# Slot table of a routed expert layer: one-hot masks column by column, on VectorE alone

### What does this kernel compute?

```python
eidx = exp_idx.T.reshape(-1)                 # 2 x 4096 choices
oh = jax.nn.one_hot(eidx, E, dtype=jnp.int32)
pos = jnp.sum((jnp.cumsum(oh, axis=0) - oh) * oh, axis=-1)
keep = pos < capacity                        # 1229 rows per expert
buf = buf.at[eidx, pos_c].add(jnp.where(keep[:, None], xk, 0.0))
h = jax.nn.gelu(jnp.einsum('ecd,edf->ecf', buf, W1) + b1[:, None, :], approximate=True)
ye = jnp.einsum('ecf,efd->ecd', h, W2) + b2[:, None, :]
gathered = ye[eidx, pos_c] * (gv * keep)[:, None]
```

### What was edited?

Each column of the masks is now a contiguous run. VectorE makes all of them: per column one compare for `lof`, and for each of the two tables one instruction that compares with `col` and scales the outcome. `lof` and `col` become float32 and are read as per-partition scalars. The parts of ScalarE and GpSimd, and the tiles `oheq` and `jp1`, go away; TensorE waits for three instructions per column, in blocks of 8 columns as before.

```diff
-        iob = sb("iob", [P, P, JC], BF16)
+        iob = sb("iob", [P, P], BF16)
...
-        lof = sb("lof", [P, J], BF16, sr)
-        col = sb("col", [P, J], BF16, sr)
-
-        ohlo = sb("ohlo", [P, J // JC, P, JC], BF16, sr)
-        oheq = sb("oheq", [P, J // JC, NC, JC], BF16, sr)
-        ohcp = sb("ohcp", [P, J // JC, 2, NC, JC], BF16, sr)
+        lof = sb("lof", [P, J], F32, sr)
+        col = sb("col", [P, J], F32, sr)
+
+        ohlo = sb("ohlo", [P, J, P], BF16, sr)
+        ohcp = sb("ohcp", [P, J, 2, NC], BF16, sr)
...
-            for n in range(0, J // JC, 2):
-                js = slice(n * JC, n * JC + JC)
-                pool.wait_ge(s_oh, 2 * n + 1)
-                pool.tensor_tensor(ohcp[:, n, 1], oheq[:, n], jp1[:, js].unsqueeze(1).broadcast_to([P, NC, JC]),
-                                   ALU.mult).then_inc(s_ohj, 1)
...
-            act.activation(iob[:], io[:].unsqueeze(2).broadcast_to([P, P, JC]), ACT.Copy).then_inc(s_iob, 1)
+            act.activation(iob[:], io[:], ACT.Copy).then_inc(s_iob, 1)
...
-            for n in range(J // JC):
-                act.wait_ge(s_oh, 2 * n + 1)
-                act.activation(ohcp[:, n, 0], oheq[:, n], ACT.Copy, scale=pcol[:, 0:1]).then_inc(s_ohp, 1)
...
             for n in range(J // JC):
-                pe.wait_ge(s_oh, 2 * n + 2)
-                pe.wait_ge(s_ohp, n + 1)
-                pe.wait_ge(s_ohj if n % 2 == 0 else s_ohj1, n // 2 + 1)
-                for j in range(JC):
-                    mm = pe.matmul(psum[:, 2, 0:2 * NC], ohlo[:, n, :, j],
-                                   ohcp[:, n, :, :, j].rearrange("p a c -> p (a c)"),
-                                   start=(n == 0 and j == 0), stop=(n == J // JC - 1 and j == JC - 1))
+                pe.wait_ge(s_oh, 3 * JC * (n + 1))
+                for j in range(n * JC, (n + 1) * JC):
+                    mm = pe.matmul(psum[:, 2, 0:2 * NC], ohlo[:, j, :],
+                                   ohcp[:, j, :, :].rearrange("p a c -> p (a c)"),
+                                   start=(j == 0), stop=(j == J - 1))
...
-            for n in range(J // JC):
-                js = slice(n * JC, n * JC + JC)
-                v.tensor_tensor(oheq[:, n], iob[:, 0:NC, :], col[:, js].unsqueeze(1).broadcast_to([P, NC, JC]),
-                                ALU.is_equal).then_inc(s_oh, 1)
-                v.tensor_tensor(ohlo[:, n], iob[:], lof[:, js].unsqueeze(1).broadcast_to([P, P, JC]),
-                                ALU.is_equal).then_inc(s_oh, 1)
-                if n % 2 == 1:
-                    v.wait_ge(s_oh, 2 * n + 1)
-                    v.tensor_tensor(ohcp[:, n, 1], oheq[:, n], jp1[:, js].unsqueeze(1).broadcast_to([P, NC, JC]),
-                                    ALU.mult).then_inc(s_ohj1, 1)
+            for j in range(J):
+                v.tensor_scalar(ohlo[:, j, :], iob[:], lof[:, j:j + 1], None, ALU.is_equal).then_inc(s_oh, 1)
+                v.tensor_scalar(ohcp[:, j, 0, :], iob[:, 0:NC], col[:, j:j + 1], pcol[:, 0:1], ALU.is_equal,
+                                ALU.mult).then_inc(s_oh, 1)
+                v.tensor_scalar(ohcp[:, j, 1, :], iob[:, 0:NC], col[:, j:j + 1], float(j + 1), ALU.is_equal,
+                                ALU.mult).then_inc(s_oh, 1)
```

More of the change, by code:

```diff
@@ L98, in adaln_block @@
         xg = sb("xg", [P, ET, DR])
-        taken = P * JC // 2 + 3 * TILES * E + 7 * TILES + J * E // 2 + 7 * NC + ET * DR
+        taken = P // 2 + 3 * TILES * E + 7 * TILES + J * E // 2 + 7 * NC + ET * DR
         sb("rest_of_x", [P, TILES * D - taken])
@@ L125, in adaln_block @@
         pcol = sb("pcol", [P, 1])
-        jp1 = sb("jp1", [P, J], BF16)
         before = sb("before", [P, P], BF16)
@@ L273, in adaln_block @@
             "mod_parts", "routing_constants", "logit_delta", "chosen_experts", "tile_sums", "y_tile_cleared"))
-        (s_rv, s_exp, s_cnt, s_oh, s_ohp, s_ohj, s_slots, s_idx) = (sem(n) for n in (
-            "routing_steps", "exp_delta", "counts_psum", "onehots", "onehots_p", "onehots_j", "slots_psum",
-            "index_tables"))
+        (s_rv, s_exp, s_cnt, s_oh, s_slots, s_idx) = (sem(n) for n in (
+            "routing_steps", "exp_delta", "counts_psum", "onehots", "slots_psum", "index_tables"))
         s_iob = sem("column_numbers")
-        s_ohj1 = sem("onehots_j_odd")
         s_warm = sem("gelu_table_loaded")
@@ L503, in routing_constants @@
                 pool.tensor_scalar(erank[:], io[:, 0:E], -1.0, float(E), ALU.mult, ALU.add).then_inc(s_rc, 1)
-                pool.tensor_scalar(jp1[:], io[:, 0:J], 1.0, 0.0, ALU.add, ALU.add).then_inc(s_rc, 1)
-                pool.wait_ge(s_rc, 13)
+                pool.wait_ge(s_rc, 12)
             def scale_wo(b):
@@ L730, in _ @@
             sweep(act, step)
-            act.wait_ge(s_rc, 13)
-            act.activation(iob[:], io[:].unsqueeze(2).broadcast_to([P, P, JC]), ACT.Copy).then_inc(s_iob, 1)
+            act.wait_ge(s_rc, 12)
+            act.activation(iob[:], io[:], ACT.Copy).then_inc(s_iob, 1)
             act.wait_ge(s_dl, 1)
             act.activation(rm["ex"][:], rm["dl"][:], ACT.Exp).then_inc(s_exp, 1)
-            for n in range(J // JC):
-                act.wait_ge(s_oh, 2 * n + 1)
-                act.activation(ohcp[:, n, 0], oheq[:, n], ACT.Copy, scale=pcol[:, 0:1]).then_inc(s_ohp, 1)
             act.activation(warm[:], ident[:, 0:1], ACT.Gelu_apprx_tanh).then_inc(s_warm, 1)
@@ L920, in _ @@
             pe.wait_ge(s_ohd, 4)
-            pe.wait_ge(s_rc, 13)
+            pe.wait_ge(s_rc, 12)
             ohf = OH[:].rearrange("p j e -> p (j e)")
@@ L1087, in select @@
                 T = ts.stop - ts.start
-                v.wait_ge(s_rc, 13)
+                v.wait_ge(s_rc, 12)
                 v.wait_ge(s_lgs, ts.stop // TG)
```

### What does the profiler show before the change?

The page is one execution under the profiler, slowest core; times in us unless marked ns, Lnnn a source line. Parts: engine busy times, 40 slices in busy tenths (PEclk is TensorE's granted clock), DMA queues, the critical chain, the costliest instruction groups (busy, mean ns, idle before and its releaser), DMA issues.

```text
span 677.1 us, 14682 instructions
## 1 busy us (share of the span) xinstructions
PE 604.6 (89%) x4470; PEld 576.5 (85%) x4471; DVE 479.6 (71%) x1206; ACT 290.1 (43%) x548; POOL 404.9 (60%) x478
## 2 busy tenths in 40 slices
PE   4877888888858988999999969999979999999995
PEld 2667788888846578999999969999979999999994
DVE  2775777777768637589688748778747876868663
ACT  4346566666451414255255316345315442435420
POOL 5278877877858251366565656755745754546444
PEclk9898999999956589999999999999998999999999
DMA  7469122122120035255444644644743635534333
GB/s 252 134 207 328 55 86 93 48 91 93 66 93 1 2 104 177 48 140 151 71 128 111 120 126 90 135 90 115 152 124 62 163 72 122 132 58 91 63 39 41
DMA packets 54275, 72.33 MB, mean 107 GB/s; under 512 B 9048, under 2 KB 45788, under 8 KB 53984
## 3 DMA queue, kind: packets, MB, share of 16 engines
q0 software_dynamic: 17488, 31.16, 24.2%
q1 hardware_dynamic: 35920, 39.16, 17.5%
q10 hardware_dynamic: 832, 1.58, 0.7%
HBM read 47.84 MB, written 24.04 MB: 106 GB/s over the span
## 4 chain that ended last, share of the span: by engine, by line
PE 65%; POOL 9%; issue 9%; DVE 8%; DMA 4%; ACT 3%; DVEq 1%; POOLq 0%; ACTq 0%; SPq 0%
PE psum L307 18%; PE psum L308 18%; PE psum L309 18%; PE psum L947 3%; PE psum L932 3%; DMA xg<-token_rows,gcur 2%; PE psum L831 2%; POOL rs_xy L357 2%; DMA wraw<-attn_wT 1%; PE psum L916 1%; DVE st_y L332 1%; ACT z L677 1%; ACT yn L718 1%; POOL xg L596 1%; DVE ysb L1143 1%
## 5 line engine op out<-in xcount | busy, mean ns | idle before, releaser
L596 POOL DMA_INDIRECT xg<-token_rows,gcur x80 | 98.9, 1236 | 135.0 <-DVE yb L1286 79.9
L614 POOL DMA_INDIRECT out<-yb,scur x77 | 128.5, 1669 | 53.3 <-issue 22.3
L307 PE MATMUL psum<-W2hi,ghi 128*128 128x256 f32 (+1 forms) x536 | 151.8, 283 | 0.0
L309 PE MATMUL psum<-W2hi,glo 128*128 128x256 f32 (+1 forms) x536 | 151.6, 283 | 0.0
L308 PE MATMUL psum<-W2lo,ghi 128*128 128x256 f32 (+1 forms) x536 | 151.6, 283 | 0.0
L760 ACT ACTIVATE g<-psum,b1c 128x256 f32<-128x256 f32 (+2 forms) x232 | 118.8, 517 | 66.3 <-PE psum L309 47.6
L307 PE MATMUL psum<-hThi,W1hi 128*128 128x256 f32 (+2 forms) x464 | 142.4, 307 | 1.7 <-DVE hTlo L1264 1.7
L308 PE MATMUL psum<-hTlo,W1hi 128*128 128x256 f32 (+2 forms) x464 | 139.8, 301 | 0.0
L309 PE MATMUL psum<-hThi,W1lo 128*128 128x256 f32 (+2 forms) x464 | 139.8, 301 | 0.0
L1297 DVE TENSOR_TENSOR glo<-g,ghi 128x256 fp32r<-128x256 f32 (+2 forms) x232 | 111.2, 479 | 8.0
L309 PEld LDWEIGHTS psum<-W2hi,glo 128*128 128x128 f32 (+1 forms) x536 | 102.0, 190 | 0.0
(11 more groups left out here) (179 smaller groups left out, 1078.1 us busy)
## 6 DMA issues: line engine op xcount, KB each, us to landing
W1raw<-w SPq DMA_DIRECT2D x8, 1024.0 KB, 5.3
W2raw<-w SPq DMA_DIRECT2D x8, 1024.0 KB, 6.3
X<-x SPq DMA_DIRECT2D x16, 256.0 KB, 3.5
token_rows<-GB SPq DMA_DIRECT2D x16, 256.0 KB, 2.7
out<-x SPq DMA_DIRECT2D x16, 256.0 KB, 2.3
token_rows<-h SPq DMA_DIRECT2D x16, 256.0 KB, 2.5
out<-zeros SPq DMA_DIRECT2D x1, 1280.0 KB, 6.8
xg<-token_rows,gcur POOLq DMA_INDIRECT x80, 3.6
```

Source lines behind the costliest of these rows:

```text
L307: eng.matmul(dst, lh, rh, start=(i == 0), stop=False)
L309: mm = eng.matmul(dst, ll, rh, start=False, stop=(i == n - 1))
L596: pool.indirect_dma_start(out=xg[:, t, :], out_offset=None, in_=rows_dram, in_offset=bass.IndirectOffsetOnAxis(ap=gcur[:, t:t + 1].bitcast ...
L614: pool.indirect_dma_start(out=out, out_offset=bass.IndirectOffsetOnAxis(ap=scur[:, t:t + 1].bitcast(U32), axis=0), in_=yb[:, t, :], in_off ...
```

### How long did it take before?

| | |
|---|---|
| time, median of 3 runs | 680.03 us (679.42 to 681.04) |
| profiled execution, its own time | 678.8 us |
| its span in the trace | 677.1 us |
| mean granted TensorE clock | 0.95 |
| busy: TensorE matmul, VectorE, ScalarE, GpSimd | 89%, 71%, 43%, 60% |

### Did it help?

Slower: a run takes 2.2% more time than it did.

The changed kernel takes 695.82 us (median of 4 runs, 693.0 to 698.08) where the kernel before takes 680.53 us beside it. The ratio is 1.0215, with a 95% interval of 1.0163 to 1.0267: slower by 15 us, above the predicted range. The interval lies wholly above 1; whether the loss is over 2% it leaves open.

What follows compares the result with a forecast made beforehand. VectorE's masks were to bound the slot matmuls: 64 columns at 0.36 us, 23 to 25 us, ending near 242 us, plus 1.5 us on TensorE, about 243.5 against 238.80, 5 us later: 685 us, range 679.5 to 694 (eight in ten).

Steps and rivals of the forecast that it cites:

- what becomes the limit: Between token routing and first expert: VectorE, with 192 small mask instructions for 20 large ones, replaces TensorE as the limit.
- the sign: For the whole kernel: slower by over 0.2%, chance 0.78; faster by over 0.2% had 0.14, within 0.2% had 0.08.
- the price of a column: VectorE's three mask instructions per column: 0.14 + 0.11 + 0.11 = 0.36 us at two bfloat16 elements per cycle, 23 us for 64.
- The slow rival: VectorE's masks at one element per cycle: 0.51 us a column, 33 us for 64, about 693 us; no separate chance given.
- The rival for a faster kernel: VectorE's masks at four elements per cycle: 0.10 + 0.09 + 0.09 us a column, kernel about 678.5 us; faster by over 0.2%: 0.14.
- TensorE's tail: After VectorE's last mask, TensorE with contiguous operands closes the last eight columns of slot matmuls in 1.5 us.

### Why was the prediction wrong?

**The cause.** The changed kernel is 15 us slower because VectorE makes 192 small mask instructions one behind the other, 33.6 us from the first start to the last end (218.11 to 251.68 us), and these are now on the path to the first gather: the last slot matmul ends at 252.99 us, where the kernel before had it at 238.80 us. Each step has a fixed 0.07 us, and each per-partition scalar that an instruction reads from memory adds a fixed 0.06 us; a column has three instructions and four such scalars. With prices measured in stretches of twelve equal instructions the sum is 192 x 0.07 = 13.4 us, 256 x 0.06 = 15.4 us, and for the elements 64 x 288 x 0.26 ns = 4.8 us: 33.6 us, where 64 columns of 0.522 us are 33.4 us.

**Right: what becomes the limit, and the sign.** The prediction said that the end of the slot matmuls sets the first expert, and that VectorE takes over from TensorE as the limit. The slot matmuls end 14.2 us later and the first transposes of gathered rows start 14.0 us later. When the 64 instructions with two scalars from memory were taken off VectorE, and ScalarE made their part of the masks, the slot matmuls ended 12.5 us sooner and the kernel took 683.18 us, 12.6 us less than the changed kernel. That run took away instructions and scalars together; the run that gave each of the three instructions two scalars kept their number, and a column rose by 0.12 us.

**Wrong: the price of a column, the step that failed.** The prediction put it at 0.36 us, by a fixed 0.07 us per instruction and two elements per cycle, and 23 to 25 us for all. It is 0.522 us. The float32 instruction with two per-partition scalars, 412 ns where one with immediates took 280 ns, was read as half the rate per element. It was the full rate and twice the price of a scalar: 256 float32 elements measured by themselves took 289 ns without such scalars and 406 ns with two, and the gap of the steps, 0.12 us, was the same with 80, 128 and 512 bfloat16 elements. So both parts were off: the rate is four elements per cycle, which makes a column 0.07 us cheaper than forecast, and the four scalars, left out of the sum, make it dearer by 0.24 us. With two scalars from memory in each of the three instructions, and the same elements, the kernel took 0.64 us a column and 702.73 us in all.

**Wrong reasons near the right numbers.** The slow rival, one element per cycle, came to 0.51 us a column and 693 us. That it is close to what was measured is luck: its mechanism isn't there. The rival for a faster kernel had the rate right, four per cycle, and missed the scalars.

**Right, with a size off: TensorE's tail.** Contiguous operands were to close the last eight columns in 1.5 us; they take 1.25 us. At the same granted clock of 0.50 a slot matmul follows the one before it after about 0.29 us in the old layout (35 in 10 us), where the elements of a column lie 8 apart, and after 0.13 us in the new one (eight in 1.25 us, of which the last itself takes 0.34 us). At the full clock the two are further apart: the old layout keeps its 0.29 us (from 220 to 223 us, at a granted clock of 1.00; from 220 to 229 us it ran 31 in 8.95 us at a mean clock of 0.68), the new one takes 0.07 us (its first eight in 0.73 us, of which the last itself takes 0.23 us). So the strided pace did not change with TensorE's clock, and the contiguous one did. This comparison is of the two traces; no run changed the layout alone. The Trainium skill, "SBUF — State Buffer", section "Door 1: The DMA port swizzle (why `[64,N]` ≈ `[32,N]`)", says that each access that crosses to a new 16-byte line of SBUF pays a penalty; 8 bfloat16 elements are 16 bytes, and the slower pace of the old layout agrees. The same section of the Trainium skill puts the step that is free at up to 8 bfloat16 elements; here a step of just 8 went with 0.29 us in place of 0.13, so by these two traces it wasn't free. The gain is some 10 us of TensorE's work (64 times 0.16 us), and it stands in the shadow of VectorE.

**Not in the sum: the clock behind the second gather.** In the profiled execution TensorE ran 3 us at the lower clock from 272 us on, after a wait of about 2 us, which cost about 1.5 us; the kernel before had the full clock behind the same wait. In the run with one signal a column it fell there as well; with two scalars in every instruction, and with ScalarE making a part of the masks, it did not. So it is no fixed part of the change, and why it comes in some executions stays open.

**The signals** were a possible cause that the prediction didn't name. With one signal a column in place of three a column stayed at 0.52 us, and the kernel took 696.39 us.

### What carries over to other kernels?

Before one large VectorE instruction is cut into many small ones, count for each small one the fixed step and one fixed price for each scalar that it reads from memory, and only then the elements: here 0.07 us, 0.06 us a scalar and 0.26 ns an element, so that at 80 elements the elements were a seventh of an instruction with one scalar. A single row with such scalars can't tell a fixed price from a lower rate; two widths can. A layout that more than halves the consumer's time (TensorE's, here) is worth nothing while the producer can't keep up, and giving a third of the producer's instructions, with half of its scalars, to an idle engine brought back 12.6 of the 15 us.

### What did the runs show of the hardware?

A per-partition scalar costs VectorE 0.06 us of its pace, whatever the width (80 to 512 elements) and type, and leaves the rate per element alone. The pace is not seen in single durations: in the mask loop these grew from 0.25 to 0.31 us while the starts kept 0.522 us a column. A large compare on VectorE, 0.48 us alone, took 1.53 to 1.55 us in the kernel before each of the four times that it started during GpSimd's multiply of the same size, and ended about 0.35 us after it. The row compare that had started ahead of the multiply kept its 0.68 us in three of the four. This is one of the four, GpSimd first and VectorE below:

```profile
221.74 1.63 POOL L576 TENSOR_TENSOR ohcp<-oheq,jp 128x640 bf16<-128x640 bf16 x1 [1.83 <-DVE oheq L1228]
...
221.58 0.68 DVE L1230 TENSOR_TENSOR ohlo<-iob,lof 128x1024 bf16<-128x1024 bf16 x1
222.18 1.54 DVE L1228 TENSOR_TENSOR oheq<-iob,col 128x640 bf16<-128x640 bf16 x1
```

In the changed kernel GpSimd is idle from 218.5 us to the end of the table, and no mask instruction is drawn out like that.

TensorE's 64 strided matmuls kept a step of 0.29 us whether the granted clock was 1.00 or 0.50; contiguous ones of the same shape took 0.07 and 0.13 us.
